# DMA transposes in place of TensorE transposes in the attention stage of an attention and FFN kernel

## The edit

The turn of the softmax weights of every step, and of the tiles from 8 on, becomes a transposing DMA on Sync's queue that writes `pwT` and `xnT` directly; tiles 0 to 7 keep TensorE. The columns that repeat at the ring's end (`dup_width`) are written by a third, smaller transposing DMA for every eighth tile. `attend(i)` moves from the end of step `i` into step `i + 1`, behind its first two dense groups; Q/K groups come ahead of V groups. The stores of super tiles to `xn_sc` move from Sync's to Pool's queue. Waits on the copies are replaced by waits on two alternating semaphores for each kind of transpose. One dense group of the feed-forward stage moves from step 29 to the end of the stage.

```diff
-FILL = {28: 2, 29: 4, 30: 3, 31: 3, 32: 3}
+FILL = {28: 2, 29: 3, 30: 3, 31: 3, 32: 3}
...
-        now = [("v", i + 4, nh) for nh in range(2)] if i + 4 < NA else []
-        if s + 1 < NS:
-            now += [("qk", s + 1, 4 * j + h) for h in range(4)]
+        now = [("qk", s + 1, 4 * j + h) for h in range(4)] if s + 1 < NS else []
+        now += [("v", i + 4, nh) for nh in range(2)] if i + 4 < NA else []
...
-    last = [("fc", 0, fc)] + [("o", NT - 1, nh) for nh in range(2)]
+    last = [("fc", 0, fc), ("fc", 0, fc + 1)] + [("o", NT - 1, nh) for nh in range(2)]
...
+def turned(t):
+
+    return (t - 8) // 2 + 1
...
     def tensor_engine(E):
+        def xn_ready(s):
+            if s < 2:
+                E.wait_ge(v_xt, 4 * s + 4)
+            else:
+                E.wait_ge(d_tx[0], 16 * turned(4 * s + 2))
+                E.wait_ge(d_tx[1], 16 * turned(4 * s + 3))
...
-        def turn_weights(i):
-            E.wait_ge(v_pw, i + 1)
...
-            for h in range(NH):
-                mm = E.transpose(pT[:, 128 * h: 128 * (h + 1)], A["pw"][:, 128 * h: 128 * (h + 1)], eye)
-            mm.then_inc(p_t, 1)
-
         def attend(i):
-            E.wait_ge(a_pt, i + 1)
+            E.wait_ge(d_tp[i % 2], 16 * (i // 2 + 1))
...
         for i in range(NA):
-            for g in BEFORE[i]:
+            for g in BEFORE[i][:2]:
                 dense(g)
-            turn_weights(i)
+            if i > 0:
+                attend(i - 1)
+            for g in BEFORE[i][2:]:
+                dense(g)
             if i + 1 in EARLY:
                 scores(i + 1)
             for g in AFTER[i]:
                 dense(g)
-            if i + 8 < NT:
-                turn_xn_tile(i + 8)
-            attend(i)
             if i + 1 < NA and i + 1 not in EARLY:
                 scores(i + 1)
-        for g in LAST:
+        for g in LAST[:2]:
+            dense(g)
+        attend(NA - 1)
+        for g in LAST[2:]:
             dense(g)
...
     def scalar_engine(E):
-        def take_weights(i):
...
-            E.activation(A["pwT"][:, w0: w0 + 1024], pT[:], AF.Copy).then_inc(a_pt, 1)
...
     def vector_engine(E):
         def normalise(t):
...
-            if t >= 2:
-                E.wait_ge(p_t, turn_xn(t - 2))
+            if 2 <= t < 10:
+                E.wait_ge(p_t, t - 1)
+            elif t >= 10:
+                E.wait_ge(d_tx[t % 2], 16 * turned(t - 2))
+                if t % 8 == 2:
+                    E.wait_ge(d_td, 16 * (t // 8))
...
         def spread(i):
...
             if i > 0:
-                E.wait_ge(p_t, turn_p(i - 1))
+                E.wait_ge(d_tp[(i - 1) % 2], 16 * ((i - 1) // 2 + 1))
...
-            if i + 8 < NT:
-                take_xn(i + 8)
...
     def sync_engine(E):
+        def turn_xn(t):
+
+            s, c0 = t // 4, 512 * (t // 4 % 2) + 128 * (t % 4)
+            n = dup_width(s)
+            E.wait_ge(v_xn, t + 1)
+            E.wait_ge(p_d, max(done_with(("v", t - 7, 1)), done_with(("qk", s - 2, 15))))
+            if t % 4 == 0:
+                E.wait_ge(d_xs[s % 2], 16 * (s // 2))
+            xnb = A["xnb"][:, C * (t % 2): C * (t % 2) + C]
+            E.dma_start_transpose(xnT[:, :, c0: c0 + 128], xnb).then_inc(d_tx[t % 2], 16)
+            if t % 8 == 0:
+                E.dma_start_transpose(xnT[:, :, 1024: 1024 + n], xnb[0:n, :]).then_inc(d_td, 16)
+
+        def turn_weights(i):
+            E.wait_ge(v_pw, i + 1)
+            if i >= 2:
+                E.wait_ge(p_o, i - 1)
+            w0 = 1024 * (i % 2)
+            E.dma_start_transpose(A["pwT"][:, w0: w0 + 1024].rearrange("p (h c) -> p h c", h=NH),
+                                  A["pw"][:]).then_inc(d_tp[i % 2], 16)
+
+        for i in range(NA):
+            turn_weights(i)
+            for t in (8, 9) if i == 0 else (i + 9,):
+                if t < NT:
+                    turn_xn(t)
+                if t + 3 < NT:
+                    load_x(t + 3)
+            if i + 9 == NT + 1:
+                E.wait_ge(d_xs[0], 16 * (NS // 2))
+                E.wait_ge(d_xs[1], 16 * (NS // 2))
+                load_xn(0)
+                load_xn(1)
+            if i >= 2:
+                store_st(i - 2)
...
     def gpsimd_engine(E):
+        def store_xn(s):
+            if s < 2:
+                E.wait_ge(v_xt, 4 * s + 4)
+            else:
+                E.wait_ge(d_tx[0], 16 * turned(4 * s + 2))
+                E.wait_ge(d_tx[1], 16 * turned(4 * s + 3))
+            E.dma_start(xn_sc[s, :, :].rearrange("p (k c) -> p k c", k=8),
+                        xnT[:, :, 512 * (s % 2): 512 * (s % 2) + 512]).then_inc(d_xs[s % 2], 16)
+
+        def due(i):
+            if i == 0:
+                store_xn(0)
+                store_xn(1)
+            elif i % 4 == 3 and i < 24:
+                store_xn((i + 5) // 4)
...
```

More of the change, by code:

```diff
@@ L97, in dense_order @@
         after.append([("o", i - 2, nh) for nh in range(2)] if i >= 2 else [])
-    last = [("fc", 0, fc)] + [("o", NT - 1, nh) for nh in range(2)]
-    rest = [("fc", 0, n) for n in range(fc + 1, 32)] + [("fc", s, n) for s in range(1, NS) for n in range(32)]
+    last = [("fc", 0, fc), ("fc", 0, fc + 1)] + [("o", NT - 1, nh) for nh in range(2)]
+    rest = [("fc", 0, n) for n in range(fc + 2, 32)] + [("fc", s, n) for s in range(1, NS) for n in range(32)]
     return first, before, after, last, rest
@@ L215, in sem @@
         return stack.enter_context(nc.semaphore("s_" + name))
-    d_c, d_bo, d_wo, d_fa, d_fb, d_cf, d_cp = (
-        sem("d_" + n) for n in ("c", "bo", "wo", "fa", "fb", "cf", "cp"))
+    d_c, d_bo, d_wo, d_td, d_fa, d_fb, d_cf, d_cp = (
+        sem("d_" + n) for n in ("c", "bo", "wo", "td", "fa", "fb", "cf", "cp"))
     d_x0 = [sem("d_x0%d" % n) for n in range(8)]
@@ L223, in build_program @@
     d_xs = [sem("d_xs%d" % n) for n in range(2)]
+    d_tx = [sem("d_tx%d" % n) for n in range(2)]
+    d_tp = [sem("d_tp%d" % n) for n in range(2)]
     d_st = [sem("d_st%d" % n) for n in range(2)]
@@ L231, in build_program @@
     p_d, p_s, p_t, p_o, p_y = (sem("p_" + n) for n in ("d", "s", "t", "o", "y"))
-    a_w, a_d, a_e, a_ln, a_rs, a_pt, a_ot, a_g = (
-        sem("a_" + n) for n in ("w", "d", "e", "ln", "rs", "pt", "ot", "g"))
+    a_w, a_d, a_e, a_ln, a_rs, a_ot, a_g = (
+        sem("a_" + n) for n in ("w", "d", "e", "ln", "rs", "ot", "g"))
     v_me, v_d, v_va, v_xn, v_xt, v_sm, v_cd, v_pw, v_dup, v_h, v_ac, v_ot = (
@@ L265, in dense @@
                     if kc == 0 and part == 0:
-                        E.wait_ge(v_xt, 4 * w + 4)
+                        xn_ready(w)
                     base = 3 * C * kc + 128 * part
@@ L274, in dense @@
                     if kc == 0 and part == 0:
-                        E.wait_ge(v_xt, 4 * super_of(w) + 4)
+                        xn_ready(super_of(w))
+                        if w % 8 == 0 and 8 <= w < 32:
+                            E.wait_ge(d_td, 16 * (w // 8))
                     base = 3 * C * kc + 2 * C + 512 * part
@@ L301, in turn_xn_tile @@
             E.wait_ge(v_xn, t + 1)
-            if 1 <= t < 8:
+            if t >= 1:
                 E.wait_ge(v_xt, t)
-            elif t >= 8:
-                E.wait_ge(a_pt, t - 8 + 1)
             for c in range(8):
@@ L423, in take_xn @@
         def take_xn(t):
-            E.wait_ge(p_t, turn_xn(t))
+            E.wait_ge(p_t, t + 1)
             E.activation(xnT[:, :, 128 * t: 128 * t + 128], pT[:].rearrange("p (k c) -> p k c", k=8),
@@ L470, in scalar_engine @@
                 exps(i)
+                evacuate(BEFORE[i][0])
+            else:
+                evacuate(BEFORE[i][0])
+                exps(i)
+            evacuate(BEFORE[i][1])
             if i > 0:
                 take_output(i - 1)
[L473 to L477, removed]
+            for n, g in enumerate(BEFORE[i][2:]):
+                if n == 0 and 0 < i and i + 10 < NT:
                     rstd(i + 10)
@@ L481, in scalar_engine @@
                 rstd(8)
-            take_weights(i)
             if i == 0:
@@ L485, in scalar_engine @@
                 rstd(10)
+        evacuate(LAST[0])
+        evacuate(LAST[1])
         take_output(NA - 1)
-        for g in LAST:
-            if g[0] == "fc":
-                evacuate(g)
         def gate(tt):
@@ L534, in take_xn @@
         def take_xn(t):
[L535 to L539, removed]
+            E.wait_ge(p_t, t + 1)
             src = pT[:].rearrange("p (k c) -> p k c", k=8)
[L541 to L544, removed]
+            E.tensor_copy(xnT[:, :, 128 * t: 128 * t + 128], src).then_inc(v_xt, 1)
         def ring_heads(s):
@@ L719, in sync_engine @@
             load_x(t)
[L720 to L724, removed]
         E.wait_ge(d_w[5], 16)
@@ L753, in store_out @@
                 d_o[tt % 3], 16)
[L756 to L761, removed]
+        store_st(NT - 1)
         E.wait_ge(d_st[0], 16 * (NT // 2))
@@ L802, in gpsimd_engine @@
             step_begins(b)
+            due(b)
```

(2 more changed lines are left out.)

## What the kernel has to compute

```python
xn = layernorm(x)                                   # x: (8, 4096, 1024)
# attention over windows of 4 rows, one starting at every second row
q, k, v = split((xn @ w_qkv)[:, idx])               # 8 heads of 128
attn = softmax(einsum('bnqhd,bnkhd->bnhqk', q, k) / 32)
o = einsum('bnhqk,bnkhd->bnqhd', attn, v)
s = scatter_add(o @ w_out + b_out, idx)             # overlapping windows are added up
# feed-forward, then a spiking neuron over 5 steps, then silu
y = square(relu(xn @ W_fc.T)) @ W_proj.T
mem = 0
for _ in range(5):
    mem = 0.9 * mem + y - (mem > 1); spikes += (mem > 1)
g = silu(spikes / 5)
out = x + s * g
```

## The kernel as it stood

| | before |
|---|---|
| time, median of 3 runs | 1460.74 us |
| time of the profiled execution | 1460.96 us |
| span of its slowest core (core 1) | 1459.3 us |
| TensorE matmul busy, share of the span | 1412.3 us, 97% |
| VectorE busy | 647.6 us, 44% |
| ScalarE busy | 394.0 us, 27% |
| TensorE busy from 200 to 300 us | 98.71 us |
| ScalarE busy from 200 to 300 us | 38.43 us |
| VectorE busy from 200 to 300 us | 50.02 us |
| mean share of the DMA engines from 60 to 125 us | 0.87 |
| mean share of the DMA engines from 200 to 300 us | 0.45 |

### One profiled run, no edit

The page is one execution under the profiler, slowest core; times in us unless marked ns, Lnnn a source line. Parts: engine busy times, 40 slices in busy tenths (PEclk is TensorE's granted clock), DMA queues, the critical chain, the costliest instruction groups (busy, mean ns, idle before and its releaser), DMA issues.

```text
span 1459.3 us, 20429 instructions; the slowest of 8 cores (1455.5 to 1459.3 us)
## 1 busy us (share of the span) xinstructions
PE 1412.3 (97%) x7274; PEld 670.7 (46%) x7274; DVE 647.6 (44%) x1168; ACT 394.0 (27%) x659; POOL 33.3 (2%) x47
## 2 busy tenths in 40 slices
PE   4899999999999999999999999999999999999997
PEld 2345545554554455444444444444444444444443
DVE  2164554555454345245246246246245245245245
ACT  2234334333433333312302301301301301301310
POOL 2000000000000010000000000000000000000000
PEclk9999999999999999999999999999999999999998
DMA  8994443434333535513012012012012102102102
GB/s 144 196 209 111 112 110 90 108 76 113 87 80 66 123 92 189 181 66 105 5 65 95 15 62 89 23 56 85 34 43 95 36 31 107 37 23 87 37 16 86
DMA packets 51137, 123.58 MB, mean 85 GB/s; under 512 B 3680, under 2 KB 18144, under 8 KB 50016
## 3 DMA queue, kind: packets, MB, share of 16 engines
q1 hardware_dynamic: 32944, 84.54, 17.1%
q0 software_dynamic: 18096, 37.75, 14.6%
HBM read 113.89 MB, written 46.14 MB: 110 GB/s over the span
## 4 chain that ended last, share of the span: by engine, by line
PE 93%; DMA 4%; DVE 1%; issue 1%; POOL 0%; ACT 0%; SPq 0%; DVEq 0%; ACTq 0%; POOLq 0%
PE pD L287 30%; PE pO L391 15%; PE pS L391 15%; PE pD L269 13%; PE pD L278 8%; PE pD L296 8%; DMA wq<-w_qkv 3%; PE pS L323 1%; PE pS L320 1%; PE pT L334 1%; PE pO L345 1%; PE pT L308 1%; DMA xs<-x 1%; POOL wq L784 0%; DVE acc L671 0%
## 5 line engine op out<-in xcount | busy, mean ns | idle before, releaser
L414 ACT ACTIVATE hrl<-pD 128x512 bf16<-128x512 f32 x256 | 153.1, 598 | 348.8 <-PE pD L287 340.9
L612 DVE TENSOR_TENSOR hsb<-hrl 128x512 bf16<-128x512 bf16 x256 | 108.3, 425 | 297.1 <-ACT hrl L414 297.0
L269 PE MATMUL pD<-xnT,wq 128*128 128x512 bf16 x1024 | 228.6, 382 | 4.6 <-DMA wq<-w_qkv 3.3
L287 PE MATMUL pD<-xnc,fcA 128*128 128x512 bf16 x1024 | 223.1, 379 | 0.0
L287 PE MATMUL pD<-xnc,fcB 128*128 128x512 bf16 x1024 | 222.3, 379 | 0.0
L269 PEld LDWEIGHTS pD<-xnT,wq 128*128 128x128 bf16 x1024 | 100.6, 98 | 127.8 <-issue 10.3
L287 PEld LDWEIGHTS pD<-xnc,fcB 128*128 128x128 bf16 x1024 | 100.0, 98 | 121.0
L287 PEld LDWEIGHTS pD<-xnc,fcA 128*128 128x128 bf16 x1024 | 100.1, 98 | 119.5
L278 PE MATMUL pD<-wq,xnT 128*128 128x512 bf16 x528 | 122.5, 386 | 7.0 <-DMA wq<-w_qkv 7.0
L496 ACT ACTIVATE gsb<-acc 128x1024 bf16<-128x1024 bf16 x32 | 33.8, 1056 | 336.6 <-DVE acc L671 336.5
L605 DVE SCALAR_TENSOR_TENSOR stt<-bo,pD 128x512 bf16<-128x512 f32 x60 | 41.2, 687 | 169.2 <-PE pD L296 169.2
(11 more groups left out here) (63 smaller groups left out, 872.8 us busy)
## 6 DMA issues: line engine op xcount, KB each, us to landing
xi<-x SPq DMA_DIRECT2D x32, 512.0 KB, 4.5
out<-xi SPq DMA_DIRECT2D x32, 512.0 KB, 3.0
xt<-x SPq DMA_DIRECT2D x24, 512.0 KB, 3.7
xn_sc<-xnT SPq DMA_DIRECT2D x8, 1024.0 KB, 6.3
st_sc<-stt SPq DMA_DIRECT2D x32, 256.0 KB, 2.5
wpr_sc<-w_projT POOLq DMA_DIRECT2D x16, 512.0 KB, 5.9
xnc<-xn_sc SPq DMA_DIRECT2D x8, 1024.0 KB, 7.1
sti<-st_sc SPq DMA_DIRECT2D x32, 256.0 KB, 4.7
```

What stands on the lines that cost most here:

```text
L269: mm = E.matmul(bank[:], A["wq"][:, base: base + 128], xnT[:, kc, c0: c0 + 512], start=(kc == 0), stop=(kc == 7))
L287: mm = E.matmul(bank[:], A["fcA" if part < 16 else "fcB"][:, w0: w0 + 128], A["xnc"][:, x0: x0 + 512], start=(kc == 0), stop=(kc == 7))
L414: E.activation(dst, pD[n % 3][:], AF.Relu if kind == "fc" else AF.Copy).then_inc(a_d, 1)
L612: E.tensor_tensor(A["hsb"][:, c0: c0 + 512], hr, hr, ALU.mult).then_inc(v_h, 1)
```

## Forecast, written ahead of the run

The prediction took TensorE to bound the kernel in the attention stage, up to about 590 us. Its terms: 1460.7 - 25 - 3 + 2 + 2 = about 1437 us, range 1428 to 1462.

## On the chip

Slower: a run takes 1.2% more time than it did.

The change made the kernel slower: it took 1475.7 to 1478.6 us, against 1460.5 and 1460.7 us of the kernel before. The ratio is 1.0116, with a 95% interval of 1.0102 to 1.013. (The machine slows one die in some executions, whatever the kernel; ratios and times here leave those out.)

The account below looks back on a forecast made before the run.

Parts of the forecast that it names:

- what leaves TensorE: Attention stage: 33 weight and 24 tile groups of eight transposes leave TensorE at 0.44 us each, saving 25 us.
- 4 to 6 us for a transposing DMA: Attention steps: estimated landing time of a transposing DMA, against 3.7 us for an ordinary 512 KB load.
- The rival of the prediction: Attention: two transposing DMAs per step fill Sync's queue beyond 16 us, about 1555 us; slower by over 2%: 0.17.
- some 12 us of slack, which covers it: Attention step: weights written by 312.96 us, read near 325.7, so the transposing DMA lands in time.
- 2 us for the early steps: Early attention steps: less slack, as first stores queue on Pool behind a 65.6 us weight load; 2 us charged.
- The end, where the attention output goes straight into its projection: End of attention: last output goes straight into its projection, with ScalarE's copy between; 2 us charged.
- the 3 us expected back: Attention stage: part of 3.5 us waiting for ring copies and 1.3 us behind a weight copy returns; 3 us counted.

## Looking back

### Why the prediction was wrong

The prediction was 1437 us, faster; the kernel took 1476 to 1479 us, slower by 1.2%.

**The main cause.** Transposing DMAs that turn softmax weights land late wherever bulk loads from Pool's queue fill the DMA engines, and TensorE, whose attention product waits for them in program order, stands idle. At the end of the stage the engines passed one packet of the transposing DMA, 1072 packets of under 512 B, for one bulk packet of 4 KB (948 to 953 in 10 us); what slows the opening is less clear, since few bytes passed there. In the changed kernel three such waits took 33.3 us on the slowest core; late loads of `x` behind them cost another 6.5 us, and slower matmuls behind the waits some 9 us by the starts in the timeline. These 49 us, less 4.5 us of waits that only the kernel before had, are about what there is to explain: 25 us gained on paper and a stage that became 20 us longer. With the casting loads of `fcA` (feed-forward weights) moved away from the opening, the kernel took 1463.5 us instead of 1478; with the weights of steps 28 to 32 also turned by TensorE again, 1441.7 us, 1.5% under the kernel before. So the loss was in these places, and the gain was there all along.

**Right: what leaves TensorE.** The prediction took 0.44 us for a group of eight transposes, from the start of the next matmul and not from the printed 0.61 us, and 25 us for 57 groups. An ordinary step fell from 16.03 to 15.13 us, by two groups. With `fcA` later and the five last steps' weights on TensorE, the remaining 52 groups brought 20.5 of 22.9 us.

**Right on an idle machine only: 4 to 6 us for a transposing DMA.** The median to landing was 4.2 us, 3.3 in an ordinary step. The rival of the prediction, a pair that always fills Sync's queue beyond a step, did not come about.

**The step that failed: "some 12 us of slack, which covers it".** The prediction let the turned weights land 4 to 6 us after their issue, well before attention reads them 12 us later. It read the slack in one ordinary step near 310 us, and the landing time from a median over 24 loads of `x`. Both hold for most of the stage. They do not hold beside bulk loads: there the weights landed 29.4 us (step 0), 16.1 us (step 28) and 12.5 us (step 32) after their issue, and TensorE came to read them 9.0, 7.5 and 9.1 us after it. The differences are the three waits; 4 to 6 us would still have fitted. The end of the stage, where `fcB` and 8 MB of projection weights are loaded and a step lasts 10 us, was not looked at for this at all.

**The term mis-sized: 2 us for the early steps.** For steps with less slack than the others the prediction charged 2 us; it measured 20.7 us, and another 6.5 us behind it, on the slowest core. Also its reason was wrong: it was to be the first stores of turned tiles, which now queue behind the load of `wo` on Pool's queue. That load had landed by 81.3 us (17.7 + 63.6). With the first two stores put back on Sync's queue the kernel took 1482.5 us, no less.

**The page of before told it.** Next to the median of 3.7 us for loads of `x` it had a load of the same 512 KB on the same queue, `b_out`, which took 18.4 us to land in the crowded opening, in part behind three loads of `x` on its own queue. Its trace also had 256 KB stores on Sync's queue that took 2.0 us at best and 8.5 us beside the loads of `fcB`. Nobody waited for these, so they cost nothing; the change put a transfer that TensorE waits for into the same queue at the same moments.

The Trainium skill, "Trainium Kernel Development and Optimization" (Key Constraints), says that DMAs issued from Sync, ScalarE and GpSimd run on the same 16 DMA engines and interleave. The trace agrees: the weights' transposing DMA took 16.1 us to landing beside Pool's loads, 3.1 us with them held back.

The Trainium skill, "DMA: Bandwidth & Descriptors" (Queues, rings and completion order), says that each engine goes round between its queues packet by packet. The trace agrees at the end of the attention stage: from 544.5 to 554.5 us 953 bulk packets passed and 948 of Sync's. In the run that cut each load of `fcB` into four, the counts were not one for one, 193 to 989 from 540 to 550 us, which the runs do not explain.

**Small terms.** The end, where the attention output goes straight into its projection, was charged with 2 us and showed a wait of 1.3 us. Of the 3 us expected back, the 1.3 us wait behind a weight copy went, but the wait for ring copies did not shrink: it was 3.5 us before and 4.4 us after the change.

### What to carry to other kernels

When work moves from an engine to a DMA, take its landing time from the most crowded stretch in which it must land, and from the worst transfer of that queue there, not from the median over the kernel; check each place where bulk loads run. Look at packets besides bytes: 256 KB in 1072 packets took 16.1 us beside bulk loads, a plain store of 256 KB 8.5 us. An in-order queue makes one late transfer into several, since the loads behind it are late too. A mixed form can keep the gain: DMA where the engines are free, TensorE in the few steps beside bulk loads (five of 33 here), or the bulk loads spread over steps that have slack.

### What the runs showed of the hardware that was not expected

Beside the bulk loads at the end of the attention stage the DMA engines passed the packets of two queues one for one, 948 to 953 in 10 us, and not byte for byte: the transposing DMA moved 0.24 MB in that time, the bulk loads 3.71 MB. A transposing DMA of 256 KB landed in 3.1 us at best and in 31.4 us at worst (a tile in the opening) in the same kernel. Beside bulk loads on another queue the issue itself was held up: the issue of one short transposing DMA took 24.9 us of Sync's queue, and 1.4 us with the loads of `fcA` moved away. Cutting one bulk load into four did not shorten its packets to its 1 KB rows (3.3 KB in the mean of that stretch), and the bytes that passed in the same time fell from 5.94 to 2.50 MB.
